# Transposes and gram matrices of a pairwise attention kernel: the two bursts placed in one step, transposes first

### What is the reference?

```python
p = x[:, ROW, :]
q = x[:, COL, :]
inner = p * q
h = jax.nn.relu(jnp.einsum('bpe,he->bph', inner, W1) + b1)
logits = jnp.einsum('bph,oh->bpo', h, W2) + b2
attn = jax.nn.softmax(logits, axis=1)
pooled = jnp.sum(inner * attn, axis=1)
return pooled @ Wl.T + bl
```

### Which lines change?

Two constants change, so that both bursts stand behind the score of the same step (8k + 3): the transposes of chunk n one step earlier, the gram of chunk n two steps later. In the three places where the order is written out (the table of places, TensorE's loop, ScalarE's loop) the transposes now come ahead of the gram. The bursts themselves, VectorE's program and SP's program stay as they are.

```diff
@@ -150,8 +150,8 @@
-        TURN_AT = -12
-        GRAM_AT = -7
+        TURN_AT = -13
+        GRAM_AT = -5
         SPREAD_AT = -3
 
         gram_after = {max(n * CHUNK_STEPS + GRAM_AT, 1 + n): n for n in range(CHUNKS)}
@@ -163,10 +163,10 @@
         for s in range(STEPS):
             place["layer", s, 0] = len(place)
             place["layer", s, 1] = len(place)
+            if s in turn_after:
+                place["turn", turn_after[s]] = len(place)
             if s in gram_after:
                 place["gram", gram_after[s]] = len(place)
-            if s in turn_after:
-                place["turn", turn_after[s]] = len(place)
 
@@ -330,10 +330,10 @@
                 first_layer(s, 1)
                 if s:
                     score(s - 1)
+                if s in turn_after:
+                    turn_chunk(turn_after[s])
                 if s in gram_after:
                     gram_matrix(gram_after[s])
-                if s in turn_after:
-                    turn_chunk(turn_after[s])
             score(STEPS - 1)
 
@@ -386,10 +386,10 @@
             for s in range(STEPS):
                 relu(s, 0)
                 relu(s, 1)
+                if s in turn_after:
+                    copy_turned(turn_after[s])
                 if s in gram_after:
                     copy_gram(gram_after[s])
-                if s in turn_after:
-                    copy_turned(turn_after[s])
```

### What did one profiled run look like?

How to read it: one execution, slowest core, us unless ns; L and a number is a source line. 1 busy time by engine, 2 the same in 40 slices (tenths; PEclk the granted TensorE clock), 3 DMA queues, 4 the chain that set the end, 5 groups by cost and what they waited for, 6 DMA issues and landing times.

```text
span 1151.4 us, 63299 instructions
## 1 busy us (share of the span) xinstructions
PE 1128.6 (98%) x29001; PEld 534.3 (46%) x29001; DVE 1056.9 (92%) x1691; ACT 982.9 (85%) x1219; POOL 0.7 (0%) x6
## 2 busy tenths in 40 slices
PE   6999999999999999999999999999999999999995
PEld 3444444444444444444444444444444444444442
DVE  7999999899999989999899998999999999998983
ACT  5888888888888888888888888888888888888884
POOL 0000000000000000000000000000000000000000
PEclk9999999999999999999999999999999999999997
DMA  2221221222121121211312212121122213113010
GB/s 58 42 66 32 61 39 29 62 40 55 36 60 35 37 64 29 66 29 34 69 28 63 40 26 66 35 59 37 30 63 39 57 34 68 30 35 69 14 43 2
DMA packets 220376, 51.31 MB, mean 45 GB/s; under 512 B 216016, under 2 KB 216016, under 8 KB 220112
## 3 DMA queue, kind: packets, MB, share of 16 engines
q1 hardware_dynamic: 220112, 47.27, 20.0%
HBM read 34.11 MB, written 13.12 MB: 41 GB/s over the span
## 4 chain that ended last, share of the span: by engine, by line
PE 98%; DVE 1%; SPq 1%; ACT 0%; DMA 0%; issue 0%; ACTq 0%
PE slot L296 60%; PE logit_bank L316 29%; PE slot L277 4%; PE slot L264 4%; DMA x_rows<-in_r_x 0%; PE slot L342 0%; SPq L193 0%; ACT hidden L369 0%; DVE weighted L468 0%; SPq L223 0%; SPq L227 0%; SPq L225 0%; SPq L230 0%; DVE logits L448 0%; DVE row_max L452 0%
## 5 line engine op out<-in xcount | busy, mean ns | idle before, releaser
L369 ACT ACTIVATE hidden<-slot,b_col 128x780 f32<-128x780 f32 x1024 | 875.9, 909 | 115.9 <-PE slot L296 115.8
L431 DVE TENSOR_TENSOR inner<-xt 128x760 f32<-128x760 f32 x1024 | 909.5, 943 | 58.8 <-PE slot L296 58.1
L296 PE MATMUL slot<-inner,w_block 64*32 64x390 f32 x16384 | 782.8, 490 | 0.0
L296 PEld LDWEIGHTS slot<-inner,w_block 64*32 64x32 f32 x16384 | 300.7, 107 | 326.4 <-issue 281.5
L316 PE MATMUL logit_bank<-hidden,w_window 64*32 64x390 f32 x8192 | 442.1, 487 | 0.6 <-ACT hidden L369 0.6
L316 PEld LDWEIGHTS logit_bank<-hidden,w_window 64*32 64x32 f32 x8192 | 152.8, 105 | 186.4 <-ACT hidden L369 81.5
L277 PEld LDWEIGHTS slot<-xt,x_scaled 64*40 64x40 f32 x4096 | 45.4, 117 | 40.6 <-issue 40.6
L353 ACT COPY xt<-slot 128x640 f32<-128x640 f32 x64 | 44.4, 694 | 19.6 <-PE slot L264 19.6
L361 ACT COPY gram_rows<-slot 128x640 f32<-128x640 f32 x64 | 44.4, 694 | 18.3 <-PE slot L277 18.3
L438 DVE TENSOR_TENSOR inner<-xt 128x80 f32<-128x80 f32 x256 | 59.5, 233 | 0.0
L264 PE MATMUL slot<-ident,x_rows 128*128 128x128 f32 x320 | 50.1, 288 | 9.3 <-DMA x_rows<-in_r_x 9.3
(11 more groups left out here) (28 smaller groups left out, 27.2 us busy)
## 6 DMA issues: line engine op xcount, KB each, us to landing
x_rows<-in_r_x SPq DMA_DIRECT2D x128, 160.0 KB, 3.0
gram<-gram_dram SPq DMA_DIRECT2D x32, 400.0 KB, 3.7
gram_dram<-gram_rows SPq DMA_DIRECT2D x512, 12.5 KB
gram_dram<-gram_rows SPq DMA_DIRECT2D x256, 25.0 KB
w_rows<-in_L_rec_W SPq DMA_DIRECT2D x2, 16.0 KB, 2.3
wl_col<-in_L_rec_Wl SPq DMA_DIRECT2D x2, 0.2 KB, 2.3
b_col<-in_L_rec_b SPq DMA_DIRECT2D x2, 0.2 KB, 2.3
w_window<-in_L_rec_W SPq DMA_DIRECT2D x2, 0.2 KB, 2.3
```

Source lines behind the costliest of these rows:

```text
L296: last = nc.tensor.matmul(banks[to:to + QUAD, ab * BANK:ab * BANK + HALF], w1_block[rows, of:of + QUAD], inner[rows, at:at + HALF], start= ...
L369: nc.scalar.activation(hidden[s % RING][:, half * PAIRS:(half + 1) * PAIRS].rearrange("p (a n) -> p a n", a=2), banks_of("layer", s, half) ...
L431: nc.vector.tensor_tensor(window_view(inner, to + half * HALF, [[PAIRS, STEP_DUOS], [SPAN, SHIFTS], [1, SPAN]]), window_view(fields, at + ...
```

### How fast was the old version?

| what | us |
|---|---|
| median of 3 runs (lowest, highest) | 1154.47 (1153.91, 1154.53) |
| profiled execution, its own time | 1153.29 |
| span of the profiled execution | 1151.4 |
| busy: TensorE matmul / VectorE / ScalarE | 1128.6 / 1056.9 / 982.9 |
| 16384 layer matmuls (line 296), busy | 782.8 |
| 8192 score matmuls (line 316), busy | 442.1 |
| 4096 gram matmuls (line 277), busy | 52.9 |
| 320 transposes (line 264), busy | 50.1 |

### What was predicted before the run?

TensorE was taken as the bound, losing time at joints between bursts. Per pair 0.78 us removed less T + 0.42 put in, with T 0.20, saves 0.16, over 62 pairs 9.9, from 1154.47 to 1144.5 us; range 1141 to 1149.5.

### What happened to the run time?

Faster: a run takes 0.93% less time than it did.

The changed kernel takes **1142.98 us** (median of 5 runs, 1142.66 to 1143.82); the kernel before, beside it, 1154.47. The ratio is 0.9907, with a 95% interval of 0.9896 to 0.9918: 9.5 to 12 us less, where 9.9 was forecast. The two profiled executions took 1153.29 and 1142.66 us, 10.6 apart, with spans of 1151.4 and 1140.8.

What follows compares the result with a forecast made beforehand.

Steps and rivals of the forecast that it cites:

- What bounds the kernel: Whole kernel: TensorE holds 98% of the last chain; in the loop it waits for nobody listed, so time goes between its instructions.
- T = 0.20: TensorE, from the last transpose's start to the first gram matmul's start: 0.20 us, most likely 0.17 to 0.27.
- 62 x 0.16 = 9.9 us: TensorE, 62 pairs of transposes and gram: each saves 0.36 - T, 0.16 us, in all 9.9 us.
- The prediction's other price: TensorE: four changes of tiling mode per pair become three, each priced at 0.14 us, saving 8.7 us instead of 9.9.
- ScalarE at no cost: ScalarE's copies out of PSUM after the pair: done 0.7 us before the next layer's second half needs the slot; cost nothing.
- VectorE at no cost: VectorE: its two pauses after the bursts become one, 0.16 us shorter; the small stall at each round's logits copy stays.
- SP, start and end at no cost: SP's queue, kernel start and end: the x load gets up to 7 us later, needed some 35 us on; nothing is late.
- the joint saves nothing: Rival, transposes to gram: two waits at the gram's head make T 0.32 to 0.40; 1152 to 1157 us; chance 0.07.
- slower by the joint: Rival, entry into the gram: costs its whole 0.42 us whatever stands ahead; 3.7 us more, 1158 us; chance 0.05.
- ScalarE becomes late: Rival, next layer's second half: two copies in a row hold it up; 8.7 us more, 1163 us; chance 0.04.
- the clock falls: Rival, TensorE after each merged burst: slow matmuls lose 1.7 us each, 105 us more, about 1250 us; chance 0.02.

### Why was the prediction right?

- **What bounds the kernel**: TensorE, by its own stream. Right: two other placements of the bursts and a lone transpose changed the time by what their joints add up to, within 1 us of the whole time.
- **T = 0.20**: measured 0.202 in every pair. The reason given also held: where the shape changes, what comes behind the joint does not matter. Gram to turn is 0.135 and gram to layer 0.133; turn to gram and turn to layer are both 0.20; score to either 0.42.
- **62 x 0.16 = 9.9 us**: measured 9.9 by the steps shown, 10.1 over all steps with bursts, in the profiled executions 10.6, in the medians 11.5 with an interval of 9.5 to 12. No term of the sum was off. The 1.5 us between the forecast of 1144.5 and the median of 1142.98 are not the joints': 0.4 is the start, and the forecast was made from a median 0.7 above those of the same kernel in the later groups. The prediction's other price, 0.14 for each change of shape, would have given 8.7, less than the steps show.
- **ScalarE at no cost**: right. Its room was put at 0.7; the extra copies measured 0.54. Two terms were off. The second half of the layer was taken to be due after half of 1.54, 0.77, and is due after 0.68. And the copy's end was taken as the moment at which TensorE could go on, while some 0.06 us pass in between (403.41 + 0.71 = 404.12, then 404.18).
- **VectorE at no cost**: right. The products' idle time for the layer went from 58.1 to 50.8 us, 7.3 less over 62 pairs, 0.12 each in place of 0.16; the small stall of each round stayed.
- **SP, start and end at no cost**: right, as the waits show.
- **The rivals**: "the joint saves nothing" by waits at a burst's head fell with the lone transpose, which has none and pays the same 0.42; "slower by the joint" with T; "ScalarE becomes late" came only with two extra copies, 1.2 us late; "the clock falls" did not occur: the stretch of the earlier trace rows has a granted clock of 1.00 after the change too.

### What carries over to other kernels?

Where TensorE is the bound and its waits are empty, read the distance from the last matmul of one burst to the first of the next, for each pair of neighbours. If shapes alternate, count the changes of shape, and put bursts of odd shapes side by side; each place's price could here be read from the trace of before, because where the shape changes the burst that ends there sets it. Before gathering further, count the instructions: a burst of many tiny matmuls can use them up faster than they are fetched.

### What was not expected of the hardware?

Blocks of 256 instructions set a second limit on TensorE here. In the kernels before and after the change no burst showed it, with 138 or fewer instructions in one go; with 256 instructions of two grams in 1.28 us pauses of up to 0.92 us came, each ending 1.3 to 1.5 us after a 16 KB packet. A single 128x128 transpose was also dearer than a fifth of a burst: 0.42 us in sum, 0.14 of it on the way in (0.42 in place of the plain 0.28), 0.26 on the way out and 0.02 in the layer behind it.
